# The older batch's layer-1 product split around the output projection in the end part of a graph attention kernel

**Profile.** One profiled execution on the slowest core, in us unless ns is written; L12 is line 12 of the kernel. 1 busy time (PEld: TensorE's weight loads), 2 busy tenths in 40 slices (PEclk: granted clock), 3 DMA queues, 4 the chain that ended last, 5 costly groups with the idle time before them and its releaser, 6 DMA issues. The chain is left out here.

```text
span 847.6 us, 25356 instructions
## 1 busy us (share of the span) xinstructions
PE 819.3 (97%) x6984; PEld 677.7 (80%) x6984; DVE 740.3 (87%) x2371; ACT 716.8 (85%) x1717; POOL 636.2 (75%) x860
## 2 busy tenths in 40 slices
PE   7899999999999999999999999999999999999976
PEld 5577888787888888788887888888788888878655
DVE  5878898989989898998989989898998989899945
ACT  4898988979888898988989898898989889898933
POOL 3647687777878878787887878788787978878863
PEclk9999999999999999999999999999999999999998
DMA  7314242332414243342423324243332423333101
GB/s 227 96 44 101 63 101 83 89 97 78 102 60 113 68 108 81 93 102 62 112 74 102 84 90 102 68 106 80 96 90 84 102 74 100 86 90 95 41 1 50
DMA packets 60895, 74.13 MB, mean 87 GB/s; under 512 B 15936, under 2 KB 33984, under 8 KB 60864
## 3 DMA queue, kind: packets, MB, share of 16 engines
q1 hardware_dynamic: 55904, 68.73, 30.3%
q10 hardware_dynamic: 4704, 4.49, 2.0%
q0 software_dynamic: 256, 0.52, 0.3%
HBM read 14.94 MB, written 8.42 MB: 28 GB/s over the span
## 5 line engine op out<-in xcount | busy, mean ns | idle before, releaser
L1235 POOL TENSOR_SCALAR probs<-probs,rden 128x512 f32<-128x512 f32 x512 | 349.4, 697 | 132.1 <-DVE rden L910 129.8
L686 ACT ACTIVATE probs<-probs,row_min 128x512 f32<-128x512 f32 x512 | 371.6, 727 | 25.2 <-DVE row_min L904 24.8
L904 DVE CUSTOM_DVE_ANT_0 probs<-s_bank,mask 128x512 f32<-128x512 f32 x512 | 335.5, 684 | 40.1 <-PE s_bank L385 33.8
L392 PE MATMUL pt_bank<-ident,probs 128*128 128x128 f32 x2048 | 271.8, 274 | 6.0 <-ACT pt L693 2.2
L392 PEld LDWEIGHTS pt_bank<-ident,probs 128*128 128x128 f32 x2048 | 236.0, 141 | 37.6 <-issue 12.8
L385 PE MATMUL s_bank<-k_stack,q_stack 96*128 96x512 f32 x512 | 196.4, 443 | 4.8 <-DVE row_min L904 2.4
L693 ACT COPY pt<-pt_bank 128x512 f32<-128x512 f32 x256 | 148.9, 582 | 41.4 <-PE pt_bank L392 39.8
L408 PE MATMUL o_bank<-pt,v_cur 128*32 128x256 f32 x2048 | 123.8, 382 | 0.1
L385 PEld LDWEIGHTS s_bank<-k_stack,q_stack 96*128 96x128 f32 x512 | 90.5, 189 | 39.0 <-issue 17.9
L686 ACT ACTIVATION_READ_ACCUMULATOR probs<-probs,row_min 128x1 f32 x512 | 100.0, 195 | 0.0
L408 PEld LDWEIGHTS o_bank<-pt,v_cur 128*32 128x32 f32 x2048 | 60.2, 109 | 43.6 <-issue 10.8
(11 more groups left out here) (120 smaller groups left out, 1336.4 us busy)
## 6 DMA issues: line engine op xcount, KB each, us to landing
q_stack<-q_hi SPq DMA_DIRECT2D x252, 64.0 KB, 2.0
k_stack<-k_hi SPq DMA_DIRECT2D x248, 64.0 KB, 2.0
x_in<-in_x_dram SPq DMA_DIRECT2D x16, 512.0 KB, 3.5
q_stack<-q_lo SPq DMA_DIRECT2D x128, 64.0 KB, 2.0
k_stack<-k_lo SPq DMA_DIRECT2D x124, 64.0 KB, 2.0
out_dram<-z SPq DMA_DIRECT2D x15, 512.0 KB, 3.0
shift_rows<-shift_scratch ACTq DMA_DIRECT2D x15, 256.0 KB, 3.5
probs<-in_adj_dram SPq DMA_DIRECT2D x1, 1024.0 KB, 7.6
```

Of the source, the lines that this page charges most:

```text
L392: mm = nc.tensor.transpose(pt_bank[:, s, kt, :], probs[:, u % RING, s, kt * P:(kt + 1) * P], ident[:, :])
L686: nc.scalar.activation(p, p, ACT.Exp, bias=row_min[:, u % RING, s:s + 1], scale=-1.0, accum_out=den[:, u % RING, s:s + 1]).then_inc(exp_do ...
L904: nc.vector.tensor_tensor_reduce(probs[:, u % RING, s, :], s_bank[:, s, :], mask0[:, 2 * place(u)[1] + s, :], 1.0, TOP, ALU.add, ALU.min, ...
L1235: nc.gpsimd.tensor_scalar(p, p, rden[:, u % RING, s:s + 1], 1.0, ALU.mult, ALU.mult).then_inc(normed, 1)
```

**Starting point.**

| | before |
|---|---|
| device time, median of 3 | 851.48 us |
| the profiled execution: device time | 849.52 us |
| the profiled execution: span in the trace | 847.6 us |
| TensorE matmul busy | 819.3 us (97%) |
| VectorE busy | 740.3 us (87%) |
| ScalarE busy | 716.8 us (85%) |
| GpSimd busy | 636.2 us (75%) |
| TensorE clock granted, mean | 0.992 |

**Computes.**

```python
# layer 0: eight heads of 32
q, k, v = split_heads(h @ Wq.T + bq), split_heads(h @ Wk.T + bk), split_heads(h @ Wv.T + bv)
scores = jnp.einsum('bhqd,bhkd->bhqk', q, k) * scale
attn = jax.nn.softmax(jnp.where(mask, -jnp.inf, scores), axis=-1)
out = merge_heads(jnp.einsum('bhqk,bhkd->bhqd', attn, v)) @ Wo.T + bo
x = _layernorm(x + out)
# layer 1: one head, 128 output features
h = jnp.einsum('bnf,fo->bno', x, W)
e = leaky_relu(h @ a[0] + swapaxes(h @ a[1], 1, 2), 0.2) + NEG * (1.0 - adj)
out = jnp.einsum('bij,bjo->bio', softmax(e, axis=-1), h)
x = _layernorm(x + jnp.concatenate([out, h], axis=-1))
```

**Change tried.** In TensorE's end part the first half of the older batch's product, with its two waits, moves ahead of the output projection; the second half stays behind it. In VectorE's end part the statistics and moments of the older batch's first half move behind its second output, so that the last batch's second residual and its moments come directly after the first output. Nothing else changes, and each engine runs the same instructions as before.

```diff
@@ TensorE
             def last_layer1(c):
 
                 pv(U // G - 1, c)
+                wait(pe, p1_done, 4 * c)
+                wait(pe, v_new_done, 2 * c + 2)
+                pv1(0, m1)
                 wait(pe, ot_lo_done, 4 * c + 4)
                 wait(pe, y_done, 2 * c + 1)
                 out_projection(1, 0)
                 out_projection(1, 1)
-                wait(pe, p1_done, 4 * c)
-                wait(pe, v_new_done, 2 * c + 2)
-                pv1(0, m1)
                 pv1(1, m2)
@@ VectorE
                 ot_low(c, U // G - 1)
                 left_output(c - 1, 0, m1)
-                left_stats(c - 1, 0)
-                left_moments(c - 1, 0)
                 residual(c, 1)
                 row_stats(c, 1)
                 row_moments(c, 1)
                 left_output(c - 1, 1, m2)
+                left_stats(c - 1, 0)
+                left_moments(c - 1, 0)
                 left_stats(c - 1, 1)
                 left_moments(c - 1, 1)
                 last_edge(c, 0)
```

**Predicted.** The end part was taken to be bound by the chain first normalisation, x1, transposes, h, edges. 851.48 - 3.0 (earlier residual) - 1.7 (clock) = 846.8 us, or 848.5 without the clock; range 845.7 to 849.0.

**After the run.** About level: a run takes 0.44% less time than it did.

The changed kernel takes 848.37 us (median of 5 runs, 845.83 to 849.24) against 851.48 us before (5 runs, 850.62 to 852.16). The medians lie 3.1 us apart, or 0.37%. The ratio of the runs is 0.9956, with a 95% interval of 0.9936 to 0.9976, which leaves 1 out: the kernel is faster.

What follows compares the result with a forecast made beforehand.

Steps and rivals of the forecast that it cites:

- The first term: End part: the last batch's second residual starts near 817.4 instead of 820.41, 3.0 us sooner.
- half a product: TensorE's end part: half of the older batch's product, now ahead of the projection, takes about 1.87 us.
- the projection: TensorE's end part: the output projection follows the half product, takes 1.54 us and ends at about 817.4.
- the residual right behind it: VectorE's end part: free since about 816.7, it starts the second residual near 817.4, as the projection ends.
- an unchanged chain of 4.45 us: End part: second residual to second x1 transposes stays 4.45 us, so the transposes start near 821.85.
- The second term: TensorE after the second x1 transposes: clock stays up with the waits closed up, worth 1.7 us; chance two in three.
- The way to slower that it feared: Low clock shifts to the stretch from 830.9, doubling TensorE's 5.06 us: costs 5 against 3 gained, 853.5; slower 0.02.
- the older batch's store stays off the path: End part: the older batch's statistics and its store were claimed not to delay the chain; no cost counted.

**Why the prediction held in direction and range, and what it missed.**

The forecast was 846.8 us (845.7 to 849.0), from 3.0 us by an earlier second residual and 1.7 us by TensorE's clock; measured were 848.37 us at first, and 847.17 us as the median of ten runs of the changed kernel.

**Main cause.** The kernel is faster because VectorE takes the last batch's second residual earlier in the end part, and the chain x1, transposes, h, edges hangs on it. Before, VectorE sat idle for 3.58 us until TensorE had done the first half of the older batch's product behind the projection, and then did 2.14 us of work on the older batch while the finished projection waited. From the start of the end part the residual came at 5.45 us in place of 8.57, and the second x1 transposes at 9.91 in place of 13.02: 3.11 us. With TensorE's half of the change alone (the product's first half ahead of the projection, VectorE's order as before) the residual came at 6.20 us and the end part shrank by 2.38 us, as much as the residual had moved (2.37). With VectorE's half alone (the statistics behind the second output, TensorE's order as before) it came at 7.16 us, 1.41 sooner. The two do not add up to 3.78, since with both VectorE is ready first and waits 0.62 us for the projection.

**The first term, 3.0 us: right.** The steps were, with what was measured in brackets: half a product 1.87 us (1.81 between the first matmuls of product and projection), the projection 1.54 us (1.52), the residual right behind it, and an unchanged chain of 4.45 us to the transposes (4.46). The working starts at 813.85 us, where the trace has the end of the attention product at 813.78, and its terms add up to 817.3 and not to the 817.4 that it names; neither slip changes the term. The residual came 5.45 us into the end part, where 817.4 would be 5.56.

**The second term, the clock, 1.7 us: right, in mechanism and size.** Before, TensorE idled 1.90 us ahead of the second x1 transposes, and the granted clock was 0.50 (the 1.2 GHz level) in the 6.1 us after them. With the change the idle time was 0.41 us and the granted clock 1.00, and the stretch from the transposes to VectorE's first edge tile fell from 5.99 to 4.25 us. The prediction's parts of it were 0.96 us on h, 0.5 on the transposes and a little on the broadcasts; the h product took 0.97 us less, the transposes 0.46. The way to slower that it feared, a low clock in the stretch that follows, did not come: the granted clock was 1.00 there too. That the clock does this by itself is shown by the kernel before with 14 unread transposes in that gap: all of its work up to the second transposes stood where it had stood, and the stretch took 4.26 us. With TensorE's half alone 1.11 us of idle time remained, the clock fell, and this second term was lost; with VectorE's half alone 0.49 us remained, and the clock stayed. That it is this one gap which decides, and not what TensorE did in the microseconds around it, is shown for the kernel before alone, where the gap was filled.

**What the sum left out, inside the end part.** Two terms that nearly cancel. The first edge mask had taken 1.39 us, because GpSimd's right output ran at the same time; after the change it took 0.68 us, which brings 0.71 us (3.63 to 2.92 us from the edges to the transposes of the probabilities). Then 0.46 us were given back ahead of the first z (2.94 to 3.40 us). In one profile of the change the first z followed the fourth mask, slowed to 1.67 us by GpSimd's output; in the other it came 1.10 us after VectorE was ready, behind that output itself. The prediction had said that the older batch's store stays off the path. That step was wrong by this 0.46 us: the chain ahead of the first z became 5.1 us shorter, while the store was issued only 3.0 us sooner (13.90 us into the end part in place of 16.91) and took 4.57 us to the start of GpSimd's output in place of 3.08. The longer store goes with VectorE's half of the change: it took 3.98 to 5.16 us in the four profiles that have it and 3.07 to 3.23 us in the four that do not, with the 14 transposes 3.23 us, where the first z lost nothing (2.94 us). Why it takes longer stays open. Together 3.11 + 1.74 + 0.71 - 0.46 = 5.10 us, and the end part measures 5.06.

**Where the rest went.** The end part gained 5.06 us, while the first medians differ by 3.1. Over all runs the mean is 851.46 us for the kernel before (54 runs, standard deviation 1.3) and 847.32 us for the changed one (10 runs, 1.2), a gain of 4.1 us with about 0.9 us of uncertainty (twice the square root of 1.32²/54 + 1.22²/10), so that 5.06 lies just outside. The step that failed here is the silent one, that everything which the change does not touch takes the same time in each execution. In the eight profiles of this study, of six kernels, the end part began between 811.84 and 816.10 us.

Between the first profiles of the two kernels these 4.26 us arise early, as the copies of v on GpSimd show. By the first copy, at 26.73 us before and 29.44 us after, it is 2.71 us. Of these 1.03 us come from the input, which TensorE could take up at 5.05 us before and at 6.08 us after, and the rest from slow matmuls: TensorE ran the first 512 column matmuls in 0.39 us from 8.8 us on in some profiles, and in 0.63 us until 11.5 to 13.9 us in others. By the second copy (46.12 and 49.60 us) 0.77 us more have come; there the granted clock reads below 1.00 from 24 to 30 us before and from 26 to 34 us after. By 170 us another 0.79 us have come, for which no cause was found. From there on the two run alike (170.2 to 795.5 us, and 174.4 to 799.7 us, each 625.3). The kernel before shows both openings, and entered its end part at 811.84 and at 814.03 us. A fast opening alone does not bring the early start: TensorE's half alone and the kernel with 14 transposes had it, and entered at 813.02 and 813.34 us. With 16 unread transposes on TensorE while the first loads travel, the changed kernel took 844.87 us (4 runs) and entered at 813.78 us.

So the nearness of 846.8 to the measured 847.17 us is in part luck: the end part gained 0.4 us more than the 4.7 of the sum, and about 0.9 us went elsewhere.

**What stays open.** The end part was profiled once or twice in each kernel, and nothing shows that it is as long in the other executions. In the 49 runs of the kernel before that have a granted clock on record besides the first profile, the 13 with a mean of 0.994 or more took 850.3 us on average, and the 36 others 851.9 us. Both of its profiles, with the low clock in the end part, have 0.992 and 0.991, and without it they would have 0.004 more (an estimate: half of the 6.8 us from about 824.3 to 831.1 us, over 847.6 us). It may therefore be that in some executions the clock stays up before the change too, and that the mean gain is smaller than the profiles say for this reason. This is argued and not shown, as the clock also falls for a varying time at 24 to 34 us. The same may hold for TensorE's half alone, whose end part was 2.68 us longer than that of the changed kernel in the profile, while its runs took only 1.0 us longer (mean 848.29 us).

It also stays open whether the changed kernel starts its end part late more often. The mean time less the profiled end part and the 1.9 us between span and device time puts the start at 813.8 us for the kernel before and 814.7 us for the changed one, at 813.0 us for TensorE's half and 814.7 us for VectorE's, and at 815.0 us for the kernel with 14 transposes, which has none of the change. That last one speaks against a link with the change, but it is an argument and not a proof.

**What to carry to other kernels.**

Where engines meet in a short serial part, look for the engine whose list puts work that nothing waits for ahead of work that the chain waits for: moving VectorE's statistics behind the residual and half a product into TensorE's wait gave 3.1 us, and no instruction was removed. Read the granted clock beside each gap of TensorE: closing a gap from 1.90 to 0.41 us was worth another 1.74 us. And before a small gain is judged by one profile, count each stage from its own start, since here the end part began up to 4.3 us later in one profile than in another.

**What the runs showed of the hardware.**

**Two levels of the clock in the end part.** Ahead of the second x1 transposes, idle times of 1.90 and 1.11 us of TensorE went with a granted clock of 0.50 to 0.53 after them, and idle times of 0.49, 0.41, 0.40 and 0.37 us with 1.00. In the kernel before TensorE was idle from 822.96 to 824.86 us, and the granted clock, read in steps of 0.5 us, was 1.00 up to 824, 0.81 in the next step and 0.50 from 824.5 us on. It rose again while 24 transposes of the identity ran, as its windows show:

```profile
830.50:831.00 0.50, 0.50 (x4) 0.50 (x3) 0.15 (x1) 0.50 (x2) 0.00 (x0) 0.50 1.06 358
831.00:831.50 0.50, 0.50 (x6) 0.50 (x5) 0.50 (x1) 0.50 (x2) 0.00 (x0) 0.86 0.42 135
831.50:832.00 0.50, 0.50 (x7) 0.50 (x6) 0.50 (x2) 0.50 (x2) 0.17 (x1) 1.00 0.00 0
```

Transposes do keep the clock up here: with 14 of them in the gap ahead of the second x1 transposes, it stayed at 1.00. The Trainium skill (TensorE: Matmul & The Clock Gate, Part 4 on the transpose mode) says that the full clock does not engage for transposes in that mode; for these fp32 transposes, which the trace records as plain matmuls, so that it does not tell whether they run in that mode, the windows show otherwise.

**An opening of varying speed that the granted clock does not show.** TensorE's transposes of the input (the first line) and its first projections, in the timeline of the kernel before and then of the changed one:

```profile
5.05 1.97 PE L353 MATMUL pt_bank<-ident,x_in 128*128 128x128 f32 x8 [0.27 <-DMA x_in<-in_x_dram]
...
8.80 0.39 PE L359 MATMUL m<-xt_lo,qkv_hi 128*128 128x512 f32 x1
9.03 0.40 PE L360 MATMUL m<-xt_hi,qkv_lo 128*128 128x512 f32 x1
```

```profile
6.08 1.97 PE L353 MATMUL pt_bank<-ident,x_in 128*128 128x128 f32 x8 [1.42 <-DMA x_in<-in_x_dram]
...
10.04 0.63 PE L359 MATMUL m<-xt_lo,qkv_hi 128*128 128x512 f32 x1
10.47 0.63 PE L360 MATMUL m<-xt_hi,qkv_lo 128*128 128x512 f32 x1
...
13.03 0.58 PE L360 MATMUL m<-xt_hi,qkv_lo 128*128 128x512 f32 x1
13.45 0.40 PE L358 MATMUL m<-xt_hi,qkv_hi 128*128 128x512 f32 x1
```

The projections start 0.23 us apart in the first and 0.43 us apart in the second. The windows of the changed kernel read a granted clock of 1.00 there all the same:

```profile
5.00:10.00 5.00, 3.37 (x13) 2.92 (x14) 2.50 (x4) 2.06 (x4) 0.00 (x0) 1.00 0.80 246
10.00:15.00 5.00, 5.00 (x18) 3.97 (x17) 1.11 (x6) 1.34 (x2) 0.00 (x0) 1.00 0.57 187
```

So near the start of a span the durations are the better witness. That it is the clock is an inference from the ratio of the spacings, and from the changed kernel with 16 transposes ahead of them, in which they took 0.39 us from 9.3 us on. The Trainium skill (TensorE: Matmul & The Clock Gate, in the part on the HAM clock gate) says that the gate judges activity on a period of its own that runs freely, so that one kernel comes up to the high clock at different points in different runs; these profiles agree, with changes at 8.8, 11.5, 12.3, 13.4 and 13.9 us.

**VectorE and GpSimd get in each other's way.** The edge mask of 512 columns, which reads two tiles in SBUF, took 0.68 us alone, and 1.39, 1.58, 1.59, 1.61 and 1.67 us when it began 0.12 to 0.35 us after GpSimd's output of 512 columns had; when it began in the last 0.46 us of that output it took 1.00 us. Where the mask began first, it took 0.68 to 0.69 us, and GpSimd's output 1.28 to 1.50 us in place of 1.18 or 1.19. The Trainium skill (GPSIMD Engine Reference, Specifications) says that GpSimd shares its SBUF interfaces with VectorE and contends with those of its instructions that run in a 2-port mode or have two SBUF inputs. These rows agree.
